# One gather for the destination rows of two edges, from group 52 on, in a three-layer edge convolution

**Profile.** How to read it: one execution, slowest core, us unless ns; L and a number is a source line. 1 busy time by engine, 2 the same in 40 slices (tenths; PEclk the granted TensorE clock), 3 DMA queues, 4 the chain that set the end, 5 groups by cost and what they waited for, 6 DMA issues and landing times.

```text
span 2279.4 us, 38239 instructions
## 1 busy us (share of the span) xinstructions
PE 1384.4 (61%) x6591; PEld 717.2 (31%) x6591; DVE 1269.7 (56%) x3277; ACT 1149.7 (50%) x2649; POOL 1683.8 (74%) x1778
## 2 busy tenths in 40 slices
PE   5661000008888888868888888868888888820000
PEld 2220000004444444434444444434444444410000
DVE  9994000004444444436666666646666666657877
ACT  0000110005555555545555555546666666668888
POOL 7777777777777777757777777757777777757776
PEclk9995555559999999989999999989999999965555
DMA  4227995234434444434444444435555555545565
GB/s 104 51 51 175 229 226 125 52 59 78 80 79 80 81 80 80 79 62 78 80 80 80 79 78 80 79 60 105 106 104 105 107 104 108 102 108 155 155 154 139
DMA packets 557275, 229.02 MB, mean 100 GB/s; under 512 B 463037, under 2 KB 527042, under 8 KB 557254
## 3 DMA queue, kind: packets, MB, share of 16 engines
q0 software_dynamic: 56448, 64.74, 18.5%
q1 hardware_dynamic: 298496, 78.63, 15.2%
q10 hardware_dynamic: 202310, 85.43, 14.1%
HBM read 137.27 MB, written 90.42 MB: 100 GB/s over the span
## 4 chain that ended last, share of the span: by engine, by line
POOL 51%; issue 30%; DMA 13%; DVE 2%; PE 2%; POOLq 1%; SPq 0%; DVEq 0%; ACT 0%; ACTq 0%
POOL rows L427 48%; DMA rows<-edge_rows,idx 7%; DMA idx<-start_of 3%; POOL rows L444 3%; DMA rows<-x_in,idx 1%; DMA idx<-dst_row 1%; DVE hidden L900 1%; PE feat_ps L525 1%; DVE hidden L920 1%; PE hidden_ps L583 1%; PE value_ps L551 0%; POOLq L267 0%; PE back_ps L564 0%; SPq L331 0%; DMA edge_rows<-made_all 0%
## 5 line engine op out<-in xcount | busy, mean ns | idle before, releaser
L427 POOL DMA_INDIRECT rows<-edge_rows,idx x784 | 739.8, 944 | 267.5 <-issue 228.6
L583 PE MATMUL hidden_ps<-feat,w_sb 128*128 128x512 f32 x1176 | 588.6, 623 | 14.3 <-DVE feat L826 6.3
L525 PE MATMUL feat_ps<-ident,rows 128*128 128x128 f32 x1176 | 191.6, 286 | 519.4 <-DMA rows<-xi_rows 317.5
L427 POOL DMA_INDIRECT rows<-x_in,idx x392 | 380.8, 971 | 120.1 <-issue 115.8
L427 POOL DMA_INDIRECT rows<-node_table,idx x392 | 369.9, 944 | 119.4 <-issue 119.4
L659 ACT ACTIVATE value<-value_ps,b_sb 64x256 f32<-64x256 f32 x588 | 276.8, 471 | 299.3 <-PE value_ps L551 289.9
L675 ACT ACTIVATE hidden<-hidden_ps,b_sb 128x512 f32<-128x512 f32 x588 | 395.7, 687 | 59.2 <-PE hidden_ps L583 43.9
L651 ACT ACTIVATE feat<-feat_ps 64x512 f32<-64x512 f32 (+1 forms) x294 | 174.5, 594 | 383.3 <-PE feat_ps L525 359.1
L525 PEld LDWEIGHTS feat_ps<-ident,rows 128*128 128x128 f32 x1176 | 128.1, 142 | 752.6 <-issue 530.2
L826 DVE TENSOR_TENSOR_SCAN feat<-same_run,feat,feat_ps 64x512 f32<-64x512 f32 (+1 forms) x194 | 248.0, 1278 | 140.8 <-PE feat_ps L525 138.5
L551 PE MATMUL value_ps<-hidden,w_sb 128*64 128x256 f32 x2352 | 320.5, 393 | 0.4 <-ACT hidden L675 0.4
(11 more groups left out here) (85 smaller groups left out, 1114.5 us busy)
## 6 DMA issues: line engine op xcount, KB each, us to landing
edge_rows<-made_all ACTq DMA_DIRECT2D x392, 128.0 KB
rows<-edge_rows SPq DMA_DIRECT2D x196, 128.0 KB
rows<-edge_rows,idx POOLq DMA_INDIRECT x980
node_table<-xt ACTq DMA_DIRECT2D x98, 132.0 KB, 2.4
xt<-x_in ACTq DMA_DIRECT2D x98, 128.0 KB, 3.7
xi_rows<-rows SPq DMA_DIRECT2D x98, 128.0 KB, 2.3
rows<-xi_rows SPq DMA_DIRECT2D x98, 128.0 KB
rows<-x_in SPq DMA_DIRECT2D x98, 128.0 KB
```

The costliest lines, as they stand in the source:

```text
L427: pool.indirect_dma_start(out=places(k, t), out_offset=None, in_=table, in_offset=bass.IndirectOffsetOnAxis(ap=idx[k][:, t:t + 1], axis=0) ...
L525: last = pe.transpose(feat_ps[k % 2][:, t:G:T], rows[k][:, t, 0:2 * D], ident[:, :])
L583: pe.matmul(hidden_ps[:, h, :], w1_sb[:, l, h * P:(h + 1) * P], feat[b][:, :], start=True, stop=True).then_inc(hidden_made, 1)
```

**Old kernel.**

| what | value |
|---|---|
| time, median of 3 (lowest to highest) | 2282.37 us (2281.9 to 2282.89) |
| time of the profiled execution, its span | 2281.11 us, 2279.4 us |
| POOL busy | 1683.8 us (74%) |
| PE busy | 1384.4 us (61%) |
| VectorE (DVE) busy | 1269.7 us (56%) |
| ScalarE (ACT) busy | 1149.7 us (50%) |
| DMA, mean | 100 GB/s |

**Computes.**

```python
def _edge_conv(x, src, dst, w1, bb1, w2, bb2):
    xi = x[dst]
    xj = x[src]
    m = jnp.concatenate([xi, xj - xi], axis=-1)
    h = jax.nn.relu(m @ w1 + bb1) @ w2 + bb2
    agg = jax.ops.segment_sum(h, dst, num_segments=N)
    cnt = jax.ops.segment_sum(jnp.ones((dst.shape[0],), h.dtype), dst, num_segments=N)
    return agg / jnp.maximum(cnt, 1.0)[:, None]

for l in range(L):                      # L = 3, x0 is the input x
    x = _edge_conv(x, src, dst, W1[l], b1[l], W2[l], b2[l])
    if l < L - 1:
        x = jax.nn.relu(x)
return _layernorm(x0 + x)
```

**Change tried.** The destination pass covers groups 0 to 51 alone. For groups 52 to 97 layer 0 gathers two edges' destination rows at once from a new table `next_table`: its row n + 1 holds node n's row in the left half, and its row n holds in the right half the row of the first node from n on that has edges. One gather at `dst + 1` of an even edge thus gives that edge's row and the next destination's; where the odd edge has the same destination as the even one, VectorE copies the even edge's row over the fetched one.

`next_table` is made in two parts: the left half by DRAM to DRAM copies from `x` on ScalarE's queue, and the right half in 49 chunks during the first 52 groups of layer 0, loaded and stored by SyncE's queue and filled by VectorE from the last node backwards. `node_table` is now built in seven pieces in one large SBUF area (`arena`), which the layers' working tiles use afterwards; the places of the nodes go through DRAM (`place_rows`) in place of TensorE's transposes. The masks `same_run` are loaded later, at group 51 of layer 0.

```diff
-XT_SLOTS = 7
-XT_ROUNDS = NG // XT_SLOTS
-CHUNK = R // XT_ROUNDS
+PER = R // P
+PIECES = 7
+PIECE = PER // PIECES
+EARLY = 52
+SEGS = 4
+SEG = PER // SEGS
+NEXT = 2
+NEXT_CHUNKS = SEG // NEXT
+AHEAD = min(-(-(NEXT_CHUNKS + SLOTS) // SLOTS) * SLOTS, EARLY)
...
+        next_table = nc.dram_tensor("next_table", [R + 1, 2 * D], F32).ap()
+        place_rows = nc.dram_tensor("place_rows", [2, R], F32).ap()
+
         def by_group(table):
             return table[0:R, :].rearrange("(g p t) d -> g p (t d)", p=P, t=T)
+
+        def by_part(table):
+            return table[0:R, :].rearrange("(p j) d -> p j d", p=P)
...
+        def over_layer(eng, l, step, lag=0, first=1):
+
+
+            if l:
+                over_groups(eng, lambda i, k: step(i, k, False), lag=lag, first=first)
+                return
+            over_groups(eng, lambda i, k: step(i, k, False), first=first, count=AHEAD, peel=2)
+            if AHEAD < EARLY:
+                with eng.Fori(AHEAD // SLOTS, EARLY // SLOTS - 1) as i:
+                    for k in range(SLOTS):
+                        step(i, k, None)
+                for n in range(EARLY - SLOTS, EARLY):
+                    step(n // SLOTS, n % SLOTS, None)
+            with eng.Fori(early_uses(), NG // SLOTS) as i:
+                for k in range(SLOTS):
+                    step(i, k, True)
+            for n in range(NG // SLOTS * SLOTS, NG + lag):
+                step(n // SLOTS, n % SLOTS, True)
...
+            over_groups(sp, first_early, lag=2, count=EARLY, peel=1)
+
+            def load_ahead(c, k):
+
+                at = bass.ds(SEG - (c + 1) * NEXT, NEXT)
+                sp.dma_start(ahead_skip[k][:, :, :], skipped[:, :].rearrange("p (s r) -> p s r", s=SEGS)[:, :, at])                    .then_inc(ahead_skip_loaded[k], 16)
+                sp.dma_start(ahead[:, k, :, :, :], by_part(x).rearrange("p (s r) d -> p s r d", s=SEGS)[:, :, at, :])                    .then_inc(ahead_loaded[k], 16)
+
+            def store_ahead(c, k):
+
+                at = bass.ds(SEG - (c + 1) * NEXT, NEXT)
+                sp.dma_start(by_part(next_table).rearrange("p (s r) d -> p s r d", s=SEGS)[:, :, at, D:2 * D],
+                             ahead[:, k, :, :, :]).then_inc(ahead_stored[k], 16)
+
+            sp.wait_ge(has_made, 4)
+            for k in range(SLOTS - 1):
+                load_ahead(k, k)
...
+                def load(i, k, late):
                     if isinstance(i, int) and i == 0:
                         return
                     n = i * SLOTS + k
@@ -366,9 +495,29 @@
                     if l == 0:
                         wait_alone(sp, places_kept, n - SLOTS + 1)
                     load_index(i, k)
-                    load_near(i, k)
-
-                over_groups(sp, load)
+                    if late:
+                        sp.dma_start(pair_idx[k][:, :], dst_after[:, cols(n)]).then_inc(pair_idx_loaded[k], 16)
+                        sp.dma_start(pair_same[k][:, :], same_prev[:, cols(n)]).then_inc(pair_same_loaded[k], 16)
+                    else:
+                        load_near(i, k)
+                    if l == 0 and late is False:
+                        c = n - SLOTS
+                        if not isinstance(c, int) or c < NEXT_CHUNKS:
+                            wait_alone(sp, ahead_made, c + 1)
+                            store_ahead(c, k)
+                        c, s, u = n - 1, slot_of(k, 1), slot_uses(i, k, 1)
+                        if not isinstance(c, int) or c < NEXT_CHUNKS:
+                            if isinstance(i, int):
+                                wait(sp, ahead_stored[s], 16 * u)
+                            else:
+                                wait_alone(sp, ahead_stored[s], 16 * u)
+                            load_ahead(c, s)
+                        if isinstance(n, int) and n == AHEAD - 1:
+                            for c in range(AHEAD - SLOTS, NEXT_CHUNKS):
+                                sp.wait_ge(ahead_made, c + 1)
+                                store_ahead(c, c % SLOTS)
+
+                over_layer(sp, l, load)
...
+            def gather(k, table, places):
+
+                for t in range(T):
+                    pool.indirect_dma_start(
+                        out=places[:, t, :], out_offset=None, in_=table,
+                        in_offset=bass.IndirectOffsetOnAxis(ap=idx[k][:, t:t + 1], axis=0)).then_inc(gathered[k], 16)
+
+            def gather_destinations(i, k):
+                wait_alone(pool, idx_loaded[k], 16 * (i + 1))
+                gather(k, x, near_half(0, k))
+
+            def gather_layer(l):
+
+                table = (node_table, edge_rows[0], edge_rows[1])[l]
+
+                def step(i, k, late):
+                    n = i * SLOTS + k
+                    if isinstance(n, int) and n == 0:
+                        if l:
+                            edges_ready(l - 1)
+                        else:
+                            pool.wait_ge(node_stored, 16 * PIECES)
+                    if late:
+                        wait_alone(pool, pair_idx_loaded[k], 16 * (i - early_uses() + 1))
+                        for a in range(T // 2):
+                            pool.indirect_dma_start(
+                                out=paired_rows[k][:, 2 * a:2 * a + 2, :].rearrange("p a d -> p (a d)"), out_offset=None, in_=next_table,
+                                in_offset=bass.IndirectOffsetOnAxis(ap=pair_idx[k][:, 2 * a:2 * a + 1], axis=0))\
+                                .then_inc(paired[k], 16)
+                    wait_alone(pool, idx_loaded[k], 16 * (gathers_before(l, k) + i + 1))
+                    gather(k, table, far_half(l, k))
+                    if l == 0 and isinstance(n, int) and n == EARLY - 1:
+                        pool.wait_ge(x_in_next, 16 * (PIECES + 2))
+                        for j in range(SLOTS):
+                            pool.wait_ge(ahead_stored[j], 16 * sum(1 for c in range(NEXT_CHUNKS) if c % SLOTS == j))
+
+                over_layer(pool, l, step)
...
+            over_groups(pool, gather_destinations, count=EARLY)
+            pool.wait_ge(after_made, 1)
+            for j in range(SEGS):
+                pool.indirect_dma_start(out=after_rows[:, j, :], out_offset=None, in_=x,
+                                        in_offset=bass.IndirectOffsetOnAxis(ap=after_row[:, j:j + 1], axis=0))                    .then_inc(after_in, 16)
+            for l in range(L):
+                gather_layer(l)
...
-            def table(i):
-                for k in range(XT_SLOTS):
-                    wait(act, xt_stored[k], 16 * i)
-                    act.dma_start(xt[k][:, :, 0:D],
-                                  by_group(x)[bass.ds(i * XT_SLOTS + k, 1), :, :].rearrange("a p (t d) -> p (a t) d", t=T))\
-                        .then_inc(xt_loaded[k], 16)
-                if isinstance(i, int) and i == 0:
-                    act.wait_ge(line_compared, 2)
-                    for a in range(2):
-                        act.dma_start(goes_on[a, :].rearrange("(h c) -> h c", c=G), line_on[:, a, :]).then_inc(line_stored, 16)
-                    act.wait_ge(line_stored, 32)
-
-
-                act.dma_start(same_run[xi_part(0), bass.ds(i * CHUNK, CHUNK)],
-                              goes_on[0:1, bass.ds(i * CHUNK, CHUNK)].broadcast_to([D, CHUNK])).then_inc(runs_in, 16)
-                act.dma_start(same_run[xi_part(1), bass.ds(i * CHUNK, CHUNK)],
-                              goes_on[1:2, bass.ds(i * CHUNK, CHUNK)].broadcast_to([D, CHUNK])).then_inc(runs_in, 16)
-                if isinstance(i, int) and i == 0:
-                    act.wait_ge(place_made, 2)
-                for k in range(XT_SLOTS):
-                    act.wait_ge(xt_loaded[k], 16 * (i + 1))
-                    act.activation(xt[k][:, :, D:W].bitcast(I32).rearrange("p t a -> p a t"),
-                                   place_t[:, :, bass.ds(i * XT_SLOTS + k, 1), :].rearrange("p a b t -> p a (b t)"),
-                                   ACT.Copy).then_inc(xt_filled, 1)
-                    act.wait_ge(xt_filled, i * XT_SLOTS + k + 1)
-                    act.dma_start(node_table.rearrange("(g p t) d -> g p (t d)", p=P, t=T)[bass.ds(i * XT_SLOTS + k, 1), :, :]
-                                  .rearrange("a p n -> p (a n)"),
-                                  xt[k][:, :, :].rearrange("p t d -> p (t d)")).then_inc(xt_stored[k], 16)
-
-            table(0)
-            with act.Fori(1, XT_ROUNDS) as i:
-                table(i)
+            act.wait_ge(line_compared, 2)
+            for a in range(2):
+                act.dma_start(goes_on[a, :].rearrange("(h c) -> h c", c=G), line_on[:, a, :]).then_inc(line_stored, 16)
+            for a in range(PIECES):
+                act.dma_start(node_rows[:, a * PIECE:(a + 1) * PIECE, 0:D], by_part(x)[:, a * PIECE:(a + 1) * PIECE, :])\
+                    .then_inc(x_in_arena[a], 16)
+            for a in range(PIECES):
```

(160 more changed lines are left out.)

123 lines of the change are left out of this document (68 added, 55 removed).

**Predicted.** The prediction took POOL to bound the kernel where the change acts: 2282 - 110 (fewer gathers) + 40 (node table wait) + 12 (late indices, masks) = 2224 us, range 2180 to 2275 us.

**Outcome.** Change in run time: +0.24%.

The changed kernel takes 2287.93 us (median), the kernel before 2282.37 us. The ratio is 1.0024, with a 95% interval of 1.0018 to 1.0030: slower by a quarter of a per cent, where 2224 us had been forecast. Of the changed kernel's 19 executions 18 lie between 2282.09 and 2294.55 us and one at 2319.86 us; those of the kernel before lie between 2280.45 and 2284.25 us. The profiled execution has a span of 2286.2 us, 6.8 us more than before.

What follows compares the result with a forecast made beforehand.

Steps and rivals of the forecast that it cites:

- POOL bounds layer 0: Where the change acts, POOL bounds the kernel; no idle time in layer 0 is put down to another engine.
- 88 gathers are worth 110 us: On POOL's path, 184 gathers go and 92 and 4 more come: 88 fewer, about 110 us at 1.25 us each.
- POOL would wait some 40 us for the node table: Before layer 0: the pass ends near 270 us, the node table's store near 315, so POOL idles about 40 us.
- VectorE had room: In layer 0: VectorE, busy 118.5 of 270 us, has room, more so at six gathers per group; no cost added.
- the chunks would nearly fill the DMA engines and delay indices: Right half in layer 0: some 100 GB/s added to 80; 12 us allowed for late indices and the masks together.
- a case that had been given 0.11: Slower kernel, chance 0.11; strongest way: small right-half packets stretch the first 52 groups from 5 to 7.5 us, about 2340 us.
- the masks at group 51 cost part of 12 us: Layer 0, group 51: loading the masks shares a 12 us allowance with late indices during the right half's transfers.
- 2282 - 110 + 40 + 12: Whole kernel: time before, less removed gathers, plus the node table wait, plus late indices and masks, gives 2224 us.

**Why the prediction was wrong.**

The forecast was 2224 us, 58 us faster; the kernel became 5.6 us slower. The main cause: taking 88 gathers away from POOL was worth about 110 us, and the change brought about 117 us of new delay to the gathers that remain. By the traces of the two kernels these are 48 us of waits for indices in the destination pass (51.2 us against 3.4), 48 us of gathers made longer ((1,056 - 944) ns x 392 + (988 - 944) ns x 92), 18 us of one wait for a pair index, and 3 us at the border of layer 1 (17.4 us against 14.4), whose cause no run shows. 117 - 110 is 7 us; the span grew by 6.8 us. With the first three losses taken out together (the load of x and the store of the node table in short pieces, no copies on VectorE for the new rows, the masks loaded in small steps) the kernel took 2175.0 us against 2281.34 before, ratio 0.9533: the gain was real, and was given back on the same engine. That last kernel leaves out the choice of the right destination rows, so 2175.0 us is the time of no complete kernel.

- **That POOL bounds layer 0, and that 88 gathers are worth 110 us: right.** With the three losses out, layer 0's gathers ran at 1.25 us each to the end, and 106 of the 110 us appeared.
- **That POOL would wait some 40 us for the node table: wrong, though the size came out alike.** The forecast had the copies of x end near 240 us and the table near 315. It put 38 MB on the DMA engines for the load of x and the copy, where the trace counts 25.7 MB (14 DMAs of 1,792 KB), and took 228 GB/s as the ceiling, where all transfers moved 274 GB/s from 65 to 120 us and 373 GB/s from 190 to 225 us. So the copies ended near 132 us, the store of the table ran from 187 to 222 us, and POOL never waited for it. Instead the pass before it was stretched: its 208 gathers ended at 323 us, not 270, through 51.2 us of waits for indices. With the load of x and the store of the table cut to pieces of 4 rows, as many bytes, those waits fell to 8.1 us and the kernel took 2241.0 us. It was not the volume: the kernel before moved 229 GB/s at a share near 0.9 and its small stores landed in 3.6 us. It was the length: with 13 KB per packet on ScalarE's queue they landed after 19.3 us, with about 1 KB per packet in 3.6 us again. Nor, by the trace, was it the size of a DMA: beside the copies into the new table, in DMAs as large but with 0.32 KB per packet, they landed after 6.0 us, and only 3.4 of the 51.2 us of waits fell there. The Trainium skill, page "DMA: Bandwidth & Descriptors", section "Queues, rings and completion order", says that a DMA engine takes turns between its queues one packet at a time. That the landings were longest beside the longest packets of the other queue agrees with it; the turns themselves no run here shows.
- **That VectorE had room (118.5 us busy of 270), so that its new work costs nothing: the step that failed.** The share of busy time says whether VectorE can do the work, not what its work does to POOL. The copies that the change added held up the gathers beside them until the copy had ended, 48 us in layer 0, and no term of the forecast stood for that. With these copies replaced by writes of one element, and all transfers kept, every gather of layer 0 took 0.94 to 0.96 us and the kernel 2234.46 us. The kernel before had shown the sign: while VectorE made a copy of 3.48 us from 197.99 us on, one gather of its destination pass took 4.52 us, the longest of that pass, whose mean was 971 ns against 944 in layer 0. The Trainium skill, page "GPSIMD Engine Reference", section "8. Key points", says that GpSimd shares its SBUF interfaces with VectorE and contends with instructions that have two SBUF inputs or run in a 2-port mode. The trace agrees that some VectorE instructions hold up a gather (1.89 us in place of 0.94); predicated copies do it by themselves in the first 52 groups, but which property of theirs does it, and what part the plain copies have, no run here separates.
- **That the chunks would nearly fill the DMA engines and delay indices: right on the load, wrong on the effect.** The first 52 groups ran at a share of 0.78, but waits for layer 0's source indices came to 3.4 us in all. With VectorE's copies gone and every chunk still transferred, no gather was long. The kernel did become slower, a case that had been given 0.11, but not for the reason named: small packets that stretch these groups to 7.5 us each. They took 5.5 us (284 us / 52), and the excess over 5 us came through VectorE.
- **That the masks at group 51 cost part of 12 us: too small.** One index wait of 18.4 us stood behind four DMAs of 1.6 MB. Loaded in 46 small steps, the wait was gone and the kernel took 2264.24 us (0.9914, 0.9890 to 0.9938); those runs spread over 25 us, so the gain is known less well than the wait.

In the sum 2282 - 110 + 40 + 12, the terms for what is given back stood at 52 us and measured 117: the longer gathers were missing from it (48 us), the wait before layer 0 was 8 us larger than the 40, by another mechanism, and the masks and the border of layer 1 came to 21 us against 12. That turned a forecast of 58 us faster into a result of 5.6 us slower.

**What to carry to other kernels.**

When the bounding engine gets less work, ask for each thing added elsewhere what it does to one instruction of that engine: compare the mean duration of the bounding instruction beside and away from the new work, since an idle share shows only room. Where a loop waits for small transfers, a bulk transfer beside it may do better in short pieces: here the destination pass waited 51 us for indices with the bulk in runs of 14 KB per partition, and 8 us with the same bytes in runs of 1 KB. And price a saving in instructions separately from what makes it possible; here both were near 110 us.

**What the runs showed of the hardware that was not expected.**

- A gather on POOL can be held open by VectorE: 0.94 us alone, up to 2.13 us beside a 128x256 copy with the predicated copy behind it, and up to 2.12 us beside two predicated copies alone. The 65 long source gathers of layer 0 ended 0.19 to 0.47 us after the last copy beside them.
- The scans, reciprocals and products that VectorE ran in layer 0 of the kernel before left every gather there at 0.94 to 0.96 us; only some instructions of VectorE have this effect.
- From 190 to 225 us, with the node table stored in runs of 14 KB, all transfers together moved 373 GB/s; with runs of 1 KB, 271 GB/s. The long runs were faster for the bulk and far slower for its neighbours (19.3 us against 3.6 us to land 128 KB).
